# Layer 0's attention with unfolded values: one block with its preparation, and queries for two tiles at once

## The diff under test

`prepare0` and `attend0` become one block in `attention0`, with all turns unrolled. The values are no longer folded through Wo. The exponentials are transposed without being divided by their sum and multiplied, in plain f32, by `blockv`: 34 columns for a pair of heads, 16 of values and a column of ones for each, so that the sums come out beside the result. VectorE divides the 256-wide result by the sums, TensorE transposes it, and six matmuls project it with Wo. Keys and values are made in plain f32. The key blocks of batch 0 are made ahead of the turns, those of the other batches by GpSimd one piece a turn. Queries are made for two tiles in one go (256 columns). The logits are computed in plain f32. `x` is loaded on ScalarE's queue, and the constants in two parts. The loading of the expert weights starts when `x` has come, not behind `prepare0`. TensorE runs ten matmuls on a zeroed tile at the start.

The removed lines are those of `prepare0` and `attend0` above; these are the added ones, with allocations, some semaphores and unchanged stages left out:

```diff
+            @block.sync
+            def _(sp):
...
+                sp.dma_start(wkr[:], wk0.rearrange("(k p) n -> p k n", p=KP)).then_inc(wk_in, 16)
...
+                for b in range(B):
+                    sp.wait_ge(x_in[b], 16)
+                for e in range(NE):
+                    sp.dma_start(w1l[:, e * KC:(e + 1) * KC, :].bitcast(F32), w1[e].rearrange("(k p) f -> p k f", p=P)).then_inc(w_in, 16)
+                    sp.dma_start(w2l[:, e * 2:(e + 1) * 2, :].bitcast(F32), w2[e].rearrange("(k p) f -> p k f", p=P)).then_inc(w_in, 16)
...
+                    sp.dma_start(xn_dram[t * P:(t + 1) * P, :], xn[:, t % 2, :]).then_inc(stored[t % 2], 16)
...
+            @block.gpsimd
+            def _(pool):
+                pool.memset(vb[:], 0.0).then_inc(zeroed, 1)
...
+                for h in range(HP):
+                    pool.memset(value_cols(h)[:, :, :, D0:DV], 1.0).then_inc(zeroed, 1)
...
+                def next_block(t):
+                    b, n = t // TPB + 1, t % TPB
+                    (dst, src), g = ((bkh, kgh), (bkl, kgl))[n % 2], n // 2
+                    pool.wait_ge(klo, 1)
+                    pool.tensor_tensor(block_heads(dst, b, g), batch_keys(src, b, g).bitcast(F32), over_keys(c("mask")), ALU.mult).then_inc(blocked, 1)
...
+                for i in range(FIRST, LAST):
+                    if has(i - 4):
+                        rstd_next(i - 4)
+                    if i % 2 == 0 and has(i + 2):
+                        q_low((i + 2) // 2)
+                    if has(i):
+                        if i < TILES - TPB:
+                            next_block(i)
+                        centre(i)
...
+            @block.scalar
+            def _(act):
+                for b in range(B):
+                    act.dma_start(xres[:, b * TPB:(b + 1) * TPB, :], x[b].rearrange("(t p) c -> p t c", p=P)).then_inc(x_in[b], 16)
...
+                def values(b):
+                    act.wait_ge(v_ready, b + 1)
+                    if b == 0:
+                        act.wait_ge(zeroed, 1 + HP)
+                    for h in range(HP):
+                        hs = slice(h * KV, (h + 1) * KV)
+                        act.copy(value_cols(h)[:, b, :, 0:D0],
+                                 ps_v[b][hs, 0:C].rearrange("p (j h d) -> p j h d", h=HP, d=D0)[:, :, h, :]).then_inc(vdone, 1)
...
+                def q_bias(u):
+                    act.wait_ge(q_ready, u + 1)
+                    if u >= 2:
+                        act.wait_ge(qlo, u - 1)
+                    if u == 0:
+                        act.wait_ge(guard, 3)
+                    for m in range(KC):
+                        act.activation(qf[:, u % 2, m, :], ps_q[:, m * 2 * P:(m + 1) * 2 * P], ACT.Identity, bias=bqs[:, m:m + 1]).then_inc(qsum, 1)
+                    act.wait_ge(qsum, KC * (u + 1))
+                    if u >= 2:
+                        act.wait_ge(s_ready, 2 * (u - 1))
+                    act.copy(qh[:, u % 2], qf[:, u % 2]).then_inc(qhi, 1)
+                def copy_scores(t):
+                    act.wait_ge(s_ready, t + 1)
+                    if t >= 2:
+                        act.wait_ge(pt_ready, 2 * (t - 1))
+                    for g in range(KC):
+                        act.copy(sc[:, t % 2, g * 512:(g + 1) * 512], ps_s[g][:]).then_inc(copied, 1)
...
+                def probs(t):
+                    act.wait_ge(pt_ready, 2 * t + 1)
+                    if t >= 1:
+                        act.wait_ge(o_ready, t)
+                    act.copy(pt[:, 0:512], ps_p0[:]).then_inc(pt0, 1)
...
+                def o_high(t):
+                    act.wait_ge(ot_ready, t + 1)
+                    if t >= 1:
+                        act.wait_ge(y_ready, t)
+                    act.copy(oh[:], ps_m[:, 0:C]).then_inc(ohi, 1)
...
+                context_twice()
+                gate()
+                wo_high()
+                for b in range(B):
+                    values(b)
+                normed(0)
+                x_high(0)
+                wq_high()
+                k_high()
+                for i in range(FIRST, LAST):
+                    if has(i - 2):
+                        probs(i - 2)
+                    if has(i - 3):
+                        o_high(i - 3)
+                    if has(i - 1):
+                        exponential(i - 1)
+                    if has(i):
+                        copy_scores(i)
+                    if has(i - 5):
+                        xn_copy(i - 5)
+                    if has(i + 4) and i + 4 > 0:
+                        x_high(i + 4)
+                    if i % 2 == 0 and has(i + 2):
+                        q_bias((i + 2) // 2)
+                    if has(i + 5) and i + 5 > 0:
+                        normed(i + 5)
...
+            @block.vector
+            def _(dve):
...
+                def normalise(t):
+                    dve.wait_ge(o_ready, t + 1)
+                    if t >= 1:
+                        dve.wait_ge(ot_ready, t)
+                    o = ps_o[:, 0:LG].rearrange("p (h d) -> p h d", d=DV)
+                    dve.reciprocal(rc[:], o[:, :, D0]).then_inc(recd, 1)
+                    dve.wait_ge(recd, t + 1)
+                    dve.tensor_tensor(on[:].rearrange("p (h d) -> p h d", d=D0), o[:, :, 0:D0], wide(rc[:], D0), ALU.mult).then_inc(onorm, 1)
+                def probs(t):
+                    dve.wait_ge(pt_ready, 2 * t + 2)
+                    if t >= 1:
+                        dve.wait_ge(o_ready, t)
+                    dve.tensor_copy(pt[:, 512:HK], ps_p1[:]).then_inc(pt1, 1)
...
+                def o_low(t):
+                    dve.wait_ge(ohi, t + 1)
+                    dve.tensor_tensor(ol[:], ps_m[:, 0:C], oh[:].bitcast(F32), ALU.subtract).then_inc(olo, 1)
...
+                def clip_and_max(t):
+                    p = t % 2
+                    dve.wait_ge(copied, KC * (t + 1))
+                    dve.tensor_scalar(sc[:, p, :], sc[:, p, :], CLAMP, -CLAMP, ALU.min, ALU.max).then_inc(clipd, 1)
+                    dve.wait_ge(clipd, t + 1)
+                    if t >= 2:
+                        dve.wait_ge(cent, t - 1)
+                    dve.tensor_reduce(mx[:, p, :], heads(sc[:, p, :]), AX.X, ALU.max).then_inc(maxd, 1)
...
+                dve.memset(warm[:].bitcast(F32), 0.0).then_inc(warmed, 1)
+                dve.memset(mhalf[:], -0.5)
+                dve.wait_ge(early_in, 16)
+                for g in range(KC):
+                    dve.tensor_scalar(bvd[:, g, :], ident, c("bv")[:, g:g + 1], None, ALU.mult).then_inc(vdiag, 1)
+                k_biased(0)
+                k_biased(1)
+                stats(0)
+                dve.wait_ge(kbias, KC)
+                nan_sum(1, ku[:].rearrange("p g n -> p (g n)"))
+                shifted(0)
+                stats(1)
+                shifted(1)
+                dve.wait_ge(wq_in, 16)
+                nan_sum(2, wqr[:].rearrange("p k n -> p (k n)"))
+                nan_sum(3, c("bq"))
+                stats(2)
+                shifted(2)
+                stats(3)
+                nan_sum(0, mv[:].rearrange("p t s -> p (t s)"))
+                dve.wait_ge(summed, NCHECK)
+                dve.tensor_tensor(bad[:], checked[:], checked[:], ALU.not_equal).then_inc(nan_ready, 1)
+                shifted(3)
+                x_low(0)
+                dve.wait_ge(nan_counted, 1)
+                dve.tensor_reduce(nbad[:], ps_bad, AX.X, ALU.add).then_inc(guard, 1)
+                dve.wait_ge(guard, 1)
+                dve.tensor_single_scalar(clean[:], nbad[:], 0.0, ALU.is_equal).then_inc(guard, 1)
+                dve.wait_ge(guard, 2)
+                dve.wait_ge(zeroed, 1 + HP + 3)
+                guarded(wqs[:].rearrange("p k n -> p (k n)"), wqr[:].rearrange("p k n -> p (k n)"), KC * C).then_inc(wqg, 1)
+                guarded(kg[:].rearrange("p g n -> p (g n)"), ku[:].rearrange("p g n -> p (g n)"), KC * B * KV).then_inc(kguarded, 1)
+                guarded(bqs[:], c("bq"), KC).then_inc(guard, 1)
+                dve.wait_ge(khi, 1)
+                for g in range(KC):
+                    dve.tensor_tensor(block_heads(bkh, 0, g), batch_keys(kgh, 0, g).bitcast(F32), over_keys(c("mask")), ALU.mult).then_inc(blocked, 1)
+                dve.tensor_tensor(kgl[:], kg[:], kgh[:].bitcast(F32), ALU.subtract).then_inc(klo, 1)
+                x_low(1)
+                dve.wait_ge(klo, 1)
+                for g in range(KC):
+                    dve.tensor_tensor(block_heads(bkl, 0, g), batch_keys(kgl, 0, g).bitcast(F32), over_keys(c("mask")), ALU.mult).then_inc(blocked, 1)
+                x_low(2)
+                x_low(3)
+                dve.wait_ge(gated, 1)
+                dve.tensor_scalar(bos[:], c("bo"), gates[:, 0:1], None, ALU.mult).then_inc(guard, 1)
+                dve.wait_ge(wohi, 1)
+                dve.scalar_tensor_tensor(out=wol[:], in0=wor[:], scalar=gates[:, 0:1], in1=woh[:].bitcast(F32), op0=ALU.mult,
```

(298 more changed lines are left out.)

469 lines of the change are left out of this document (108 added, 361 removed).

## The program it belongs to

```
q = (layernorm(x) @ Wq + bq)                   # 16 heads of 16
k, v = ctx @ Wk + bk, ctx @ Wv + bv            # 64 keys a batch, ctx has 192 columns
attn = softmax(clip(q @ k.T * 16**-0.5, -1e4, 1e4)); where any NaN: 1/64
x = x + tanh(g_xattn[0]) * ((attn @ v) @ Wo + bo)
x = x + tanh(g_ffn[0]) * moe(layernorm(x))     # 8 experts, 2 chosen; its logits = layernorm(x) @ Wg.T + bg
x = x + tanh(g_xattn[1]) * attention1(layernorm(x), ctx)
x = x + tanh(g_ffn[1]) * mlp(layernorm(x))
```

## The kernel as it stood

| | us |
|---|---|
| time, median of 3 | 609.45 (608.82 to 609.94) |
| span of the profiled execution | 605.6 |
| PE busy | 459.9 (76%) |
| DVE busy | 436.3 (72%) |
| ACT busy | 305.3 (50%) |
| POOL busy | 351.4 (58%) |

### Profiler output for the unedited kernel

One profiled execution on the slowest core, in us unless ns is written; L12 is line 12 of the kernel. 1 busy time (PEld: TensorE's weight loads), 2 busy tenths in 40 slices (PEclk: granted clock), 3 DMA queues, 4 the chain that ended last, 5 costly groups with the idle time before them and its releaser, 6 DMA issues. The chain is left out here.

```text
span 605.6 us, 9449 instructions
## 1 busy us (share of the span) xinstructions
PE 459.9 (76%) x2834; PEld 407.9 (67%) x2835; DVE 436.3 (72%) x851; ACT 305.3 (50%) x619; POOL 351.4 (58%) x297
## 2 busy tenths in 40 slices
PE   3758799999872536999999885946999999742433
PEld 3747689999871434888888664834999999732323
DVE  4972788999887993444444489884788887469985
ACT  5664666666522501465555464733454455247352
POOL 2563788887753912366666274624676776427851
PEclk9886799999995755999999889887999999957676
DMA  8019000000003105333333131310000000000012
GB/s 262 3 43 360 15 18 19 18 17 18 19 26 103 42 0 150 103 100 102 104 104 99 58 104 54 90 34 0 1 0 2 0 1 0 1 17 1 9 62 69
DMA packets 28034, 33.73 MB, mean 56 GB/s; under 512 B 3424, under 2 KB 23520, under 8 KB 28000
## 3 DMA queue, kind: packets, MB, share of 16 engines
q1 hardware_dynamic: 24544, 23.87, 12.3%
q0 software_dynamic: 3456, 9.44, 5.7%
HBM read 23.86 MB, written 9.44 MB: 55 GB/s over the span
## 5 line engine op out<-in xcount | busy, mean ns | idle before, releaser
L884 POOL DMA_INDIRECT moe_gathered_tile<-normed_tokens,ffn_token_of_slot x40 | 38.6, 964 | 57.2 <-PE moe_ps_xt L904 38.7
L997 DVE TENSOR_TENSOR moe_at_lo<-moe_ps_at,moe_at_hi 128x256 fp32r<-128x256 f32 x40 | 17.0, 425 | 46.5 <-ACT moe_at_hi L966 46.5
L577 POOL TENSOR_TENSOR att_scores<-att_scores,att_recip 128x1024 f32<-128x1024 f32 x16 | 35.4, 2215 | 25.2 <-DVE att_recip L619 25.2
L1347 POOL TENSOR_TENSOR att_scores<-att_scores,att_recip 128x1024 f32<-128x1024 f32 x16 | 30.5, 1905 | 29.1 <-DVE att_recip L1385 29.1
L938 PE MATMUL moe_ps_h<-ffn_w_hi,moe_xt_hi 128*128 x80 | 39.1, 489 | 0.0
L494 PE MATMUL att_ps_y<-a_b_hi,att_pt_hi 128*128 128x256 f32 (+1 forms) x128 | 37.2, 290 | 1.9 <-DVE att_pt_lo L613 1.9
L1310 PE MATMUL att_ps_y<-a_b_hi,att_pt_hi 128*128 128x256 f32 (+1 forms) x128 | 36.1, 282 | 3.1 <-DVE att_pt_lo L1391 3.1
L1310 PE MATMUL att_ps_y<-a_b_hi,att_pt_lo 128*128 128x256 f32 (+1 forms) x128 | 36.0, 281 | 0.0
L1310 PE MATMUL att_ps_y<-a_b_lo,att_pt_hi 128*128 128x256 f32 (+1 forms) x128 | 36.0, 281 | 0.0
L494 PE MATMUL att_ps_y<-a_b_hi,att_pt_lo 128*128 128x256 f32 (+1 forms) x128 | 35.8, 279 | 0.0
L976 ACT COPY moe_expert_tile<-moe_ps_y 128x256 f32<-128x256 f32 x40 | 14.9, 373 | 41.2 <-PE moe_ps_y L950 41.2
(11 more groups left out here) (307 smaller groups left out, 1903.5 us busy)
## 6 DMA issues: line engine op xcount, KB each, us to landing
expert_out<-moe_expert_tile SPq DMA_DIRECT2D x40, 128.0 KB, 1.7
ffn_w_lo<-in_w SPq DMA_DIRECT2D x8, 512.0 KB, 7.4
xres<-in_x SPq DMA_DIRECT2D x4, 512.0 KB, 8.7
ffn_w_lo<-in_w SPq DMA_DIRECT2D x8, 256.0 KB, 7.9
normed_tokens<-att_xn SPq DMA_DIRECT2D x16, 128.0 KB, 1.7
out<-xres SPq DMA_DIRECT2D x8, 256.0 KB, 2.2
second_vo_raw<-in_wo SPq DMA_DIRECT2D x8, 128.0 KB, 2.7
second_kq_raw<-in_wqt SPq DMA_DIRECT2D x8, 128.0 KB, 3.7
```

The costliest lines, as they stand in the source:

```text
L577: pool.tensor_tensor(heads(sc[:, p, :]), heads(sc[:, p, :]), wide(rc[:, p, :]), ALU.mult).then_inc(normd, 1)
L884: pool.indirect_dma_start(xg[:, j % 2, :], None, xn_dram, bass.IndirectOffsetOnAxis(ap=token[:, j:j + 1], axis=0)).then_inc(x_in[j % 2], 16)
L997: dve.tensor_tensor(al[:, p, :], ps_a[:, p, 0:FF], ah[:, p, :].bitcast(F32), ALU.subtract).then_inc(alo, 1)
L1347: pool.tensor_tensor(heads(sc[:, p, :]), heads(sc[:, p, :]), wide(rc[:, p, :]), ALU.mult).then_inc(normd, 1)
```

## Measured

Run time went up by 0.76%.

The changed kernel takes 613.36 us (median of 5, 610.86 to 615.39) against 609.45; the ratio is 1.0076, with an interval from 1.0044 to 1.0107. It is slower by 0.8%, clear of the noise but under the 2% from which the forecast's chances count a kernel as slower; 35 us less were forecast.

The account below looks back on a forecast made before the run. The prediction took a loop of score copy, clip, maximum, centring and exponential to bound layer 0's attention turns. Savings of 21 us in the fill, 12 in fifteen turns and 2 in the tail made 35 us: 574 us, range 561 to 589.

Parts of the forecast that it names:

- the forecast's chances: For the whole kernel's time: 0.94 for faster, 0.02 for the same, 0.04 for slower.
- the price of a turn: Layer 0's attention, per tile: five loop operations at 5.86 us plus 0.7 us signals and queueing, 6.6 us against 7.43.
- The 0.7 us: Allowance for signals and queueing in each attention turn, added to 5.86 us of operations to make 6.6 us.
- 12 us of expected gain: Layer 0's attention turns: fifteen turns were to save 0.83 us each, 12 us in all.
- the forecast loop: In each attention turn, copy of scores, clip, maximum, centring and exponential were to limit, at 6.6 us with signals and queueing.
- The fill: Layer 0's attention up to the first clip: from 55.96 us to about 35 us, 21 us saved by dropping preparation.
- The guard's copies: In the fill, copies everything must follow, at 25.92 us before; they were to gain little, behind statistics of all x.
- The tail: End of layer 0's attention, after the turns: a longer chain of small steps but shorter turns, 2 us less.
- The way to the other side that the prediction named: Attention turns: TensorE at lower clock, full-precision value matmuls, 9.2 us a tile, 27 us lost, 613 us; slower had 0.04.

## Review

### Why the prediction was wrong

- **Main cause.** The change made queries for two tiles at once, late in TensorE's turn, and left their low part ahead of the centring in GpSimd's in-order queue. So every second tile's centring stood 2.80 us (mean) behind a maximum that was ready. With this one operation a turn later, and nothing else moved, the kernel took 592.38 us instead of 613.36 and a tile 7.28 us instead of 8.60. That is 21 of the 39 us between the forecast and the measured time. Half of 2.80 us is 1.40 us a tile; the tile fell by 1.32. In one of these turns GpSimd idled 7.43 us in front of the low part, whose input was missing, while the key block behind it could have run, and in the last 1.5 us the centring too. The Trainium skill ("TensorE: Matmul & The Clock Gate", "Architectural detail: the array is 16× 32×32, not 1× 128×128") calls GpSimd's queue strict FIFO for each of its cores. This trace agrees: in those 7.43 us nothing passed the waiting operation.
- **The step that failed** was the price of a turn: copy, clip, maximum, centring and exponential, 5.86 us, and 0.7 us for signals and queueing, 6.6 us in all. The five durations held (copy 1.07 us, clip 0.69, maximum 1.22, centring 1.90, exponential 1.06). The 0.7 us was a guess. A turn cost 8.60 us, 2.0 us more: 1.32 of them were GpSimd's queue, as the run with the low part a turn later shows, because the order of each queue was not walked with the new time at which the queries come. The 0.68 us that are left go, by the trace, to a longer loop that the forecast had not followed. Together the two turned 12 us of expected gain into a loss of 17.6.
- **Even without that wait the forecast loop was not the limit.** A tile then cost 7.28 us. Taking the late exponential out of the way on top of that (594.86 us, tile 7.29) or halving the value matmuls (591.66 us, tile 7.28) changed nothing. The trace shows a longer loop: maximum, VectorE's residual, statistics and division, TensorE's transposition and scores, copy, clip, maximum. One turn of it took 7.52 us with the scores at the full clock, and 8.48 us with them at the low one. That this loop sets the 7.28 us was read and not tested.
- **The fill** was right in kind, mis-sized: 17.4 us instead of 21. The guard's copies came 2.6 us earlier (23.34 against 25.92), but from there to the first clip it took 15.2 us, where 8 to 9 had been estimated without rows for the steps. They were 5.3 us until the query matmuls start (which need two normalised and transposed tiles now), 2.9 for these, 2.9 for bias, high and low part, 2.9 for the scores and 1.2 for their copy. Some 2.6 us of it is the clock, 0.50 from 28 to 37 us: the twelve query and six score matmuls that follow, mostly at the full clock, took 1.7 and 1.6 us.
- **The tail** was forecast 2 us shorter and came out 3.9 us longer (24.52 against 20.59 us), at a granted clock of 0.70 there against 0.91 before. Whether the clock or the longer chain of steps did it, no run tells.
- **The way to the other side that the prediction named**, TensorE at its lower clock and filled by full-precision value matmuls, gave nearly the measured time (613 us) by another cause, so that its number came out by chance. Halving those matmuls left a tile at 8.56 us. The clock was a follower: over the turns it rose from 0.84 to 0.93 of 2.4 GHz when GpSimd's order was mended, with the same work for a tile on TensorE, which had stood waiting for the divided result (10.2 us in all) and for the logits (7.8 us). It carried a part of the gain: the six score matmuls of a tile took 2.14 us (mean) with the changed kernel's order and 1.89 with the mended one, 0.25 us less, against the 1.32 us by which a tile fell. The Trainium skill (the same page, "What's actually happening") lists an idle array at 1.2 GHz, half of the full clock. The trace of the changed kernel agrees on the level; it fell behind a wait and not in it: TensorE stood 2.21 us for the logits, until 117.53 us, and the granted clock was 1.00 from 116 to 118 us, 0.79 in the next two and 0.50 from 120 to 122.
- **Work removed was not time removed.** VectorE's busy time in 60 us of turns fell from 54.33 to 37.86 us and GpSimd's from 48.21 to 29.40. For a tile that is, by 7.43 and 8.60 us a tile, about 6.7 and 5.4 us of VectorE and 6.0 and 4.2 of GpSimd. Yet a tile became 1.17 us dearer: TensorE and VectorE had been full before, and now the engines waited for each other.

### What to carry to other kernels

Price a software pipeline by its loops and by the order of every queue: for each operation ask what stands ahead of it on its engine, and when that one's input comes. Work batched for two turns comes late in one of them; place its consumer behind the operations of the critical loop, or a turn later. When the busy time falls and the turn doesn't, look for an operation that starts late though its input is ready.

### What the runs showed of the hardware that was not expected

A plain f32 matmul of 128x128 by 34 columns shows as two records and 0.23 us at the full clock (sixteen records in 1.87 us), the fp32r one as one record and 0.12 us (eight in 0.96 us).
